# An attention loop with the scores of the next group made between value products and transposes

## The chip, the cores and the metric

The kernel runs on one core of a Trainium2 chip. The metric is device time in microseconds (us) of one execution; the lower, the better. The engines are called TensorE (PE in the rows, PEld its weight loads), VectorE (DVE), ScalarE (ACT), GpSimd (POOL) and SyncE (SP); each works through its own instructions in order and waits on semaphores for the others.

## The reference, cut to what matters

Two transformer-like layers on x of shape 4 x 256 x 128: attention in hyperbolic space and a mixture of experts, then a low-rank adapted block and a quantised feed-forward block. The change lies in the attention alone, with 16 heads of 8 values, 4 batch items of 256 tokens:

```python
q = _to_heads(plin(xm, w_q, b_q))
k = _to_heads(plin(xm, w_k, b_k))
v = _to_heads(plin(xm, w_v, b_v))
qt, kt, vt = (logmap0(q), logmap0(k), logmap0(v))
scores = jnp.einsum('bhqd,bhkd->bhqk', qt, kt) / math.sqrt(HD)
attn = jax.nn.softmax(scores, axis=-1)
out_h = expmap0(jnp.einsum('bhqk,bhkd->bhqd', attn, vt))
attn_out = plin(_from_heads(out_h), w_o, b_o)
...
x = x + _L0_ffn_ref(_L0_cond_ref(x, ...), ...)
x = x + _L1_ffn_ref(_L1_cond_ref(x, ...), ...)
```

## The kernel before

The program is one block with the instructions of each engine written out by hand, so the order in the code is the order on the engine. Attention runs over 16 groups (`NGRP`): a group is four heads of one batch item, and four groups make a batch item. For each group TensorE does four kinds of work:

- Two score units, `scores(2 * grp)` and `scores(2 * grp + 1)` (line 520). A unit is two heads: four matmuls of 32 rows by 256 columns, two for each half of the keys. The even unit of a group uses the row strips from 0 and 32, the odd one those from 64 and 96 (`r0`). A unit writes two of four PSUM banks, 0 and 1 or 2 and 3, so unit n waits until the exponential of unit n - 2 has read them (`exp_done`).
- Four q/k transposes, `qk_transposes(grp + 4)` (line 505), for a later batch item: sixteen calls in all, four per batch item, the first four ahead of the loop. All calls in the loop write one bank (4), so each waits for VectorE's copy of the call before (`qkT_copy`, line 1361). The first score unit of a batch item needs all four copies of that item.
- Two output transposes, `o_transposes(grp - 2)` (line 544), which turn the value product of two groups ago; VectorE copies them out into `o_acc` (`o_copy`, line 1370).
- The value product of the group before, `values(grp - 1)` (line 533): eight matmuls of 128 rows by 32 columns, each of which the trace records as two. It waits for that group's exponentials, and VectorE copies its result to `oT_sb` (`oT_copy`, line 1420).

ScalarE makes one exponential of 128 x 1024 for each score unit (line 927), in order, into a ring of four buffers (`pexp`). In the same queue it has two castings of q and k after units 1 and 3, and after unit 20 the squares of the outputs of the first two batch items (line 918), for which VectorE has to finish `head_outputs(0, 0)` (lines 1390 and 1391), placed at the end of group 9 of its own loop. That part needs `o_copy(7)`. Further parts of the first half of the heads follow in groups 11 to 14.

Behind the loop the last value product is copied, transposed and copied again, and the projection `w_o` and all later stages depend on it.

Of the kernel before, what the change touches and what calls it, by code (L numbers as in the profile page):

```python
# [49 lines left out]
def program(nc, a, out, cw_dram):  # L50
# [30 lines left out]
    with ctx:  # L81
# [5 lines left out]
        def sem(name):  # L87
            if name not in sems:
                sems[name] = ctx.enter_context(nc.semaphore(name))
            return sems[name]  # L90
# [176 lines left out]
        def qkT_bank(n):  # L267

            return 4 + n % 2 if n < 2 * TB else 4
# [164 lines left out]
        def _(pe):  # L434
# [61 lines left out]
            def qk_transposes(n):  # L496

                t, src = n // 2, (qs, ks)[n % 2]
                pe.wait_ge(sem(("qks_ready", "qks_second")[t // HT]), n % 2 + 1)
                if n >= 2 * TB:  # L500
                    pe.wait_ge(sem("qkT_ready"), n)
                elif n >= 2:
                    pe.wait_ge(sem("qkT_ready"), n - 1)
                for g in range(4):
                    m = T.transpose(PS[:, qkT_bank(n), g * P:(g + 1) * P],  # L505
                                    src[:, t, 4 * g:4 * g + 4, :, :].rearrange("p h c d -> p (h c d)"), ident[:, :])
                m.then_inc(sem("qkT_mm"), 1)
# [3 lines left out]
            def scores(n):  # L511
                b, g, pr = n // NU, (n % NU) // 2, n % 2
                if n % NU == 0:
                    pe.wait_ge(sem("qkT_ready"), 4 * (b + 1))
                if n >= 2:
                    pe.wait_ge(sem("exp_done"), n - 1)
                for kt in range(TB):
                    for j in range(2):
                        r0 = 32 * (2 * pr + j)
                        m = T.matmul(PS[:, 2 * (n % 2) + j, kt * S:(kt + 1) * S],  # L520
                                     qkT[r0:r0 + 32, b % 2, 1, g, kt * P:(kt + 1) * P],
                                     qkT[r0:r0 + 32, b % 2, 0, g, :], start=True, stop=True)
                m.then_inc(sem("scores_mm"), 1)

            def values(grp):
                b, g = grp // 4, grp % 4
                pe.wait_ge(sem("exp_done"), 2 * grp + 2)
                pe.wait_ge(sem(("vs_ready", "vs_second")[b // 2]), 1)
                if grp >= 2:
                    pe.wait_ge(sem("oT_copied"), grp - 1)  # L530
                for kt in range(TB):
                    for j in range(4):
                        m = T.matmul(PS[32 * j:32 * j + 32, 5 + grp % 2, 0:S],  # L533
                                     vs[:, b * TB + kt, 4 * g + j, :],
                                     pexp[:, (2 * grp + j // 2) % 4, (2 * (j % 2) + kt) * S:(2 * (j % 2) + kt + 1) * S],
                                     start=(kt == 0), stop=(kt == TB - 1))
                m.then_inc(sem("values_mm"), 1)

            def o_transposes(grp):
                pe.wait_ge(sem("oT_copied"), grp + 1)  # L540
                if grp >= 1:
                    pe.wait_ge(sem("o_copied"), grp)
                for i in range(TB):
                    m = T.transpose(PS[:, 7, (grp % 2) * S + i * P:(grp % 2) * S + (i + 1) * P],
                                    oT_sb[:, grp % 2, i * P:(i + 1) * P], ident[:, :])
                m.then_inc(sem("o_mm"), 1)
# [18 lines left out]
            for n in range(2 * TB):  # L565
                qk_transposes(n)
            NGRP = B * NU // 2
            for grp in range(NGRP):
                if grp == 0:
                    pe.wait_ge(sem("hcT_ready"), 1)  # L570
                scores(2 * grp)
                if grp == 0:
                    pe.wait_ge(sem("gates_ready"), 2)
                scores(2 * grp + 1)
                if grp + 4 < NGRP:
                    qk_transposes(grp + 4)
                if grp >= 2:
                    o_transposes(grp - 2)
                if grp >= 1:
                    values(grp - 1)  # L580
            values(NGRP - 1)
            o_transposes(NGRP - 2)
            o_transposes(NGRP - 1)

# [16 lines left out]
            m.then_inc(sem("foldT_mm"), 1)  # L601
            pe.wait_ge(sem("o_copied"), NGRP)
            pe.wait_ge(sem("wq_steps"), 9)
# [527 lines left out]
        def _(dve):  # L1131
# [223 lines left out]
            def qkT_copy(n):  # L1355

                b, i, k = n // (2 * TB), n // 2 % TB, n % 2
                dve.wait_ge(sem("qkT_mm"), n + 1)
                if n % (2 * TB) == 0 and b >= 2:
                    dve.wait_ge(sem("scores_mm"), NH // 2 * (b - 1))  # L1360
                V.tensor_copy(qkT[:, b % 2, k, :, i * P:(i + 1) * P],  # L1361
                              PS[:, qkT_bank(n), :].rearrange("p (g n) -> p g n", g=4)).then_inc(sem("qkT_ready"), 1)
# [3 lines left out]
            def o_copy(grp):  # L1366
                b, g = grp // 4, grp % 4
                dve.wait_ge(sem("o_mm"), grp + 1)
                for i in range(TB):
                    m = V.tensor_copy(o_acc[:, b * TB + i, 4 * g:4 * g + 4, :],  # L1370
                                      PS[:, 7, (grp % 2) * S + i * P:(grp % 2) * S + (i + 1) * P]
                                      .rearrange("p (h c) -> p h c", h=4)[:, :, 0:HD + 1])
                m.then_inc(sem("o_copied"), 1)
# [6 lines left out]
            NGRP = B * NU // 2  # L1380
# [35 lines left out]
            def oT_copy(grp):  # L1416
                dve.wait_ge(sem("values_mm"), grp + 1)
                if grp >= 2:
                    dve.wait_ge(sem("o_mm"), grp - 1)
                V.tensor_copy(oT_sb[:, grp % 2, :], PS[:, 5 + grp % 2, 0:S]).then_inc(sem("oT_copied"), 1)  # L1420
# [3 lines left out]
            def first_clamp(part):  # L1424

                r, n2, t, w = (st[:, i, 0:HT] for i in (14, 15, 16, 45))
                if part == 0:
                    rsqrt_guess(r, n2)
                    rsqrt_square(r, n2, t, A_MAX)
                else:  # L1430
                    rsqrt_quads(t, w, A_MAX)
                    rsqrt_finish(r, t, w, A_MAX)
                    step(V.tensor_scalar(r, r, 1.0, None, ALU.min))

            for grp in range(NGRP):

                if grp + 4 < NGRP:
                    qkT_copy(grp + 4)
                if grp >= 2:
                    o_copy(grp - 2)  # L1440
                if grp >= 1:
                    oT_copy(grp - 1)

                for part in HEADS_WITH.get(grp, ()):
                    head_outputs(0, part)
                if grp == NGRP - 2:
                    first_clamp(0)
                if grp == NGRP - 1:
                    first_clamp(1)
# [142 lines left out]
            grp = biased.rearrange("p (g e) -> p g e", e=EG)  # L1592
# [215 lines left out]
```

## Time and profile before

| | us |
|---|---|
| median of three runs | 362.03 (360.4 to 362.41) |
| the profiled execution | 362.59 |
| its span, first to last instruction | 360.5 |
| TensorE busy in the span | 309.3 (86%) |
| VectorE busy | 284.7 (79%) |
| ScalarE busy | 196.6 (55%) |
| attention loop, first score unit to last value product | 47.65 to 89.69 |

The profile gives busy times, and the trace gives for any stretch what each engine did and what it waited for. A matmul's length in the rows includes its way through the array, so consecutive matmuls overlap in the records; what a step costs TensorE is read from its start to the start of the next step. The granted clock of TensorE is given as a share of full speed: 0.50 or 1.00.

### The profile page before, as it was taken

How to read it: one execution, taken by the hardware profiler on the slowest of the kernel's cores; microseconds unless marked ns; L12 is line 12 of the kernel's file. 1: busy time of each engine (PE TensorE's matmuls, PEld its weight loads, DVE VectorE, ACT ScalarE, POOL GpSimd, SP SyncE). 2: the span in 40 equal slices, each digit the busy share in tenths (PEclk: the TensorE clock that was granted, in tenths of full speed). 3: DMA queues.
4: the chain of work that ended last, by engine and by line, in shares of the span. 5: the costliest groups of instructions: out<-in, count | busy, mean ns of one | idle time of the engine just before them, and what ended most of it. 6: DMA issues, size and time to landing. Idle time of an engine off the chain costs nothing.

```text
span 360.5 us, 5653 instructions
## 1 busy us (share of the span) xinstructions
PE 309.3 (86%) x1598; PEld 224.2 (62%) x1598; DVE 284.7 (79%) x769; ACT 196.6 (55%) x363; POOL 63.0 (17%) x65
## 2 busy tenths in 40 slices
PE   4888789999699781698999999999999998992655
PEld 3655546654499481544777888888888886530335
DVE  4989944567799759588689999998998998668991
ACT  2322666877454116751656576666666665359720
POOL 6000529300000000200022223222232240000200
PEclk9976558999995565589999999999999999997678
DMA  5700000000900000000499977777787620000001
GB/s 141 183 11 2 0 0 2 3 0 3 302 20 3 0 0 2 0 2 0 125 212 215 202 190 186 161 170 185 171 179 175 160 60 1 0 0 0 1 2 58
DMA packets 34468, 28.17 MB, mean 78 GB/s; under 512 B 20931, under 2 KB 30159, under 8 KB 34320
## 3 DMA queue, kind: packets, MB, share of 16 engines
q1 hardware_dynamic: 34448, 27.93, 32.7%
q8 instruction: 10, 0.16, 0.2%
q14 instruction: 10, 0.08, 0.1%
HBM read 27.13 MB, written 0.79 MB: 77 GB/s over the span
## 4 chain that ended last, share of the span: by engine, by line
PE 57%; DVE 24%; issue 9%; ACT 7%; DMA 1%; POOL 1%; DVEq 0%; POOLq 0%; ACTq 0%
PE PS L696 33%; PE PS L533 4%; PE PS L505 3%; PE PS L520 2%; PE PS L835 2%; DVE pmax L1684 2%; PE PS L486 2%; PE PS L818 2%; ACT pexp L927 1%; ACT SQ L945 1%; DMA xt<-in_x_dram 1%; DVE BIG L1352 1%; PE PS L822 1%; DVE qkv L1741 1%; PE PS L679 1%
## 5 line engine op out<-in xcount | busy, mean ns | idle before, releaser
L696 PE MATMUL PS<-hTs,wsplit 128*128 128x512 f32 x384 | 99.8, 395 | 0.2
L696 PEld LDWEIGHTS PS<-hTs,wsplit 128*128 128x128 f32 x384 | 71.5, 188 | 19.5 <-POOL wsplit L413 1.6
L413 POOL TENSOR_TENSOR wsplit<-BIG,wsplit 128x384 fp32r<-128x384 f32 x32 | 32.6, 1021 | 160.9 <-ACT wsplit L1038 114.8
L1008 ACT ACTIVATE SQ<-PS 128x512 f32<-128x512 f32 (+1 forms) x66 | 39.5, 599 | 35.0 <-PE PS L696 32.6
L696 PE MATMUL PS<-qkT,wsplit 128*128 128x512 f32 x192 | 55.3, 397 | 1.1 <-DVE qkT L1646 1.0
L1570 DVE TENSOR_TENSOR PS<-SQ,PS 128x512 f32<-128x512 f32 x62 | 43.0, 693 | 10.7 <-PE PS L696 5.5
L1015 ACT ACTIVATE qkT<-PS 128x512 fp32r<-128x512 f32 x62 | 37.1, 599 | 15.3 <-DVE PS L1652 15.0
L1646 DVE TENSOR_TENSOR qkT<-PS,qkT 128x512 fp32r<-128x512 f32 x62 | 42.6, 686 | 2.5 <-ACT qkT L1015 0.8
L1652 DVE TENSOR_TENSOR PS<-PS,BIG 128x512 f32<-128x512 f32 x62 | 42.8, 690 | 0.0
L696 PEld LDWEIGHTS PS<-qkT,wsplit 128*128 128x128 f32 x192 | 35.9, 188 | 10.1 <-DVE qkT L1646 1.9
L927 ACT ACTIVATE pexp<-PS 128x1024 f32<-128x1024 f32 x32 | 31.0, 1022 | 10.4 <-PE PS L520 10.3
L1361 DVE CAST qkT<-PS 128x512 fp32r<-128x512 f32 x16 | 11.1, 692 | 12.3 <-PE PS L505 12.2
L465 PE MATMUL PS<-ident,u 128*128 128x128 f32 x32 | 7.7, 396 | 13.5 <-DVE u L1527 9.9
L533 PE MATMUL PS<-pexp,BIG 128*32 128x256 f32 x256 | 18.2, 405 | 0.1
L1038 ACT ACTIVATE wsplit<-BIG 128x384 fp32r<-128x384 f32 x30 | 15.5, 517 | 1.4 <-DMA BIG<-in_L_ffn_We_down_dram 1.4
L634 PEld LDWEIGHTS PS<-hcT,BIG 128*128 128x128 f32 x64 | 15.3, 335 | 0.0
L634 PE MATMUL PS<-hcT,BIG 128*128 128x4 f32 x64 | 15.3, 377 | 0.0
L505 PE MATMUL PS<-ident,BIG 128*128 128x128 f32 x64 | 13.4, 350 | 2.1 <-DVE BIG L1352 2.1
L465 PEld LDWEIGHTS PS<-ident,u 128*128 128x128 f32 x32 | 5.1, 198 | 16.0 <-DVE u L1527 10.5
L520 PEld LDWEIGHTS PS<-qkT 32*128 32x128 f32 x128 | 8.2, 206 | 9.4 <-issue 4.1
L520 PE MATMUL PS<-qkT 32*128 32x256 f32 x128 | 12.6, 359 | 1.5 <-DVE qkT L1361 0.9
L801 PE MATMUL PS<-ident,gmx 128*128 128x128 f32 x5 | 1.7, 343 | 12.2 <-DVE gmx L1699 12.2
(342 smaller groups left out, 491.8 us busy)
## 6 DMA issues: line engine op xcount, KB each, us to landing
BIG<-cw_dram SPq DMA_DIRECT2D x60, 256.0 KB, 4.0
BIG<-in_L_cond_W_dram SPq DMA_DIRECT2D x1, 2048.0 KB, 8.8
BIG<-in_L_ffn_We_gate_dram SPq DMA_DIRECT2D x32, 64.0 KB, 3.4
BIG<-in_L_ffn_We_up_dram SPq DMA_DIRECT2D x32, 64.0 KB, 3.1
BIG<-in_L_ffn_We_down_dram SPq DMA_DIRECT2D x32, 64.0 KB, 2.9
xt<-in_x_dram SPq DMA_DIRECT2D x1, 512.0 KB, 4.0
out_dram<-pexp SPq DMA_DIRECT2D x2, 256.0 KB, 2.4
w_ada<-in_L_cond_w_ada_dram SPq DMA_DIRECT2D x1, 384.0 KB, 4.0
```

The lines of the kernel that those rows point to most:

```text
L413: G.tensor_tensor(wsplit[:, j, :, 1, :], ringw[:, j, :, :], wsplit[:, j, :, 0, :].bitcast(F32), ALU.subtract).then_inc(sem("w_split"), 1)
L505: m = T.transpose(PS[:, qkT_bank(n), g * P:(g + 1) * P], src[:, t, 4 * g:4 * g + 4, :, :].rearrange("p h c d -> p (h c d)"), ident[:, :])
L520: m = T.matmul(PS[:, 2 * (n % 2) + j, kt * S:(kt + 1) * S], qkT[r0:r0 + 32, b % 2, 1, g, kt * P:(kt + 1) * P], qkT[r0:r0 + 32, b % 2, 0, g ...
L533: m = T.matmul(PS[32 * j:32 * j + 32, 5 + grp % 2, 0:S], vs[:, b * TB + kt, 4 * g + j, :], pexp[:, (2 * grp + j // 2) % 4, (2 * (j % 2) + ...
L634: m = T.matmul(PS[:, 3, :].rearrange("p (k b r) -> p k b r", k=4, b=B)[:, k, :, r], w2v[:, k, :, r], hcT[:, :], start=True, stop=True)
L696: m = T.matmul(dst, w[:, cw_, 0:n], x[:, cx, :], start=(start and i == 0), stop=(stop and i == 2), skip_group_check=skip)
L927: A.activation(pexp[:, n % 4, :], PS[:, 2 * (n % 2):2 * (n % 2) + 2, :].rearrange("p a n -> p (a n)"), ACT.Exp, scale=1.0 / math.sqrt(HD)) ...
L1008: A.activation(sil[0:m, par, :], PS[0:m, par, :], ACT.Silu).then_inc(sem("silu_done"), 1)
L1015: A.activation(hsplit[:, slot, 0, :], mixed_home(par, first), ACT.Copy).then_inc(sem("hi_done"), 1)
L1570: V.tensor_tensor(dst, sil[0:m, par, :], PS[0:m, 2 + par, :], ALU.mult).then_inc(sem(done), 1)
L1646: V.tensor_tensor(hsplit[:, slot, 1, :], mixed_home(par, first), hsplit[:, slot, 0, :].bitcast(F32), ALU.subtract).then_inc(sem("lo_done"), 1)
L1652: V.tensor_tensor(mixed_home(par, first), tb[:, par, :] if first else PS[:, 6 + par, :], ringc[:, j, par * HALF:(par + 1) * HALF], ALU.mul ...
```

## The change

The loop is turned by one score unit. Unit 0 is made ahead of the loop. A group then opens with its odd unit, goes on with the value product of the group before, makes the even unit of the next group, and ends with q/k and output transposes. In the last group of each batch item (`grp % 4 == 3`) the q/k transposes stand right after the first unit instead, because the even unit that follows needs their copies. VectorE's copies are put in the matching order. The work itself is unchanged.

```diff
@@ -565,19 +565,21 @@
             for n in range(2 * TB):
                 qk_transposes(n)
             NGRP = B * NU // 2
+            pe.wait_ge(sem("hcT_ready"), 1)
+            scores(0)
+            pe.wait_ge(sem("gates_ready"), 2)
             for grp in range(NGRP):
-                if grp == 0:
-                    pe.wait_ge(sem("hcT_ready"), 1)
-                scores(2 * grp)
-                if grp == 0:
-                    pe.wait_ge(sem("gates_ready"), 2)
                 scores(2 * grp + 1)
-                if grp + 4 < NGRP:
+                if grp % 4 == 3 and grp + 4 < NGRP:
+                    qk_transposes(grp + 4)
+                if grp >= 1:
+                    values(grp - 1)
+                if grp + 1 < NGRP:
+                    scores(2 * grp + 2)
+                if grp % 4 != 3 and grp + 4 < NGRP:
                     qk_transposes(grp + 4)
                 if grp >= 2:
                     o_transposes(grp - 2)
-                if grp >= 1:
-                    values(grp - 1)
             values(NGRP - 1)
             o_transposes(NGRP - 2)
             o_transposes(NGRP - 1)
@@ -1434,12 +1436,14 @@
 
             for grp in range(NGRP):
 
-                if grp + 4 < NGRP:
+                if grp % 4 == 3 and grp + 4 < NGRP:
+                    qkT_copy(grp + 4)
+                if grp >= 1:
+                    oT_copy(grp - 1)
+                if grp % 4 != 3 and grp + 4 < NGRP:
                     qkT_copy(grp + 4)
                 if grp >= 2:
                     o_copy(grp - 2)
-                if grp >= 1:
-                    oT_copy(grp - 1)
 
                 for part in HEADS_WITH.get(grp, ()):
                     head_outputs(0, part)
```

On TensorE, group 4 of the kernel before and the start of group 5 (L520 score units, here two of them as eight matmuls; L505 q/k transposes; L544 output transposes; L533 value product):

```order
L520 MATMUL PS<-qkT 128x256 x8
L505 MATMUL PS<-ident,BIG 128x128 x4
L544 MATMUL PS<-ident,oT_sb 128x128 x2
L533 MATMUL PS<-pexp,BIG 32x256 x8
L520 MATMUL PS<-qkT 128x256 x8
```

The two units of a group are one piece. On TensorE now, group 3, the last of a batch item, and group 4:

```order
L520 MATMUL PS<-qkT 128x256 x4
L505 MATMUL PS<-ident,BIG 128x128 x4
L533 MATMUL PS<-pexp,BIG 32x256 x8
L520 MATMUL PS<-qkT 128x256 x4
L544 MATMUL PS<-ident,oT_sb 128x128 x2
L520 MATMUL PS<-qkT 128x256 x4
L533 MATMUL PS<-pexp,BIG 32x256 x8
L520 MATMUL PS<-qkT 128x256 x4
L505 MATMUL PS<-ident,BIG 128x128 x4
L544 MATMUL PS<-ident,oT_sb 128x128 x2
```

Each unit of four matmuls stands alone between steps of another kind. On VectorE before, groups 9 and 10 (L1361 copies q/k transposes, L1370 output transposes, L1420 the value product; L1390 and L1391 are the first part of the head outputs):

```order
L1361 CAST qkT<-PS 128x4x128
L1370 COPY o_acc<-PS 128x36 x2
L1420 COPY oT_sb<-PS 128x256
L1390 RECIPROCAL nh<-o_acc 128x64
L1391 TENSOR_TENSOR qkv<-o_acc,nh 128x512
L1361 CAST qkT<-PS 128x4x128
L1370 COPY o_acc<-PS 128x36 x2
L1420 COPY oT_sb<-PS 128x256
```

On VectorE now, the same groups (the lines are two further down, L1363 for L1361 and so on):

```order
L1422 COPY oT_sb<-PS 128x256
L1363 CAST qkT<-PS 128x4x128
L1372 COPY o_acc<-PS 128x36 x2
L1392 RECIPROCAL nh<-o_acc 128x64
L1393 TENSOR_TENSOR qkv<-o_acc,nh 128x512
L1422 COPY oT_sb<-PS 128x256
L1363 CAST qkT<-PS 128x4x128
L1372 COPY o_acc<-PS 128x36 x2
```

The copy of the value product comes first in a group, and the copy into `o_acc`, which the head outputs read, comes last.

## Rows read from the trace of the kernel before

**Rows 1.** Stretches: us, busy time (xinstructions) of each engine, granted clock, DMA share, GB/s

```profile
47.65:56.80 9.15, 8.97 (x62) 5.45 (x66) 3.07 (x7) 7.51 (x8) 4.96 (x3) 0.50 0.00 0
59.79:69.33 9.54, 9.54 (x125) 6.00 (x121) 5.28 (x16) 7.76 (x9) 6.44 (x7) 1.00 0.01 3
69.33:79.72 10.39, 10.03 (x126) 6.28 (x122) 6.40 (x18) 8.49 (x10) 0.00 (x0) 1.00 0.00 1
79.72:88.57 8.85, 8.53 (x108) 4.43 (x105) 6.66 (x29) 7.76 (x8) 0.00 (x0) 1.00 0.01 3
```

**Rows 2.** Timeline of TensorE, groups 4 and 5: start, us, what, [idle before]

```profile
59.79 0.78 PE L520 MATMUL PS<-qkT 32*128 32x256 f32 x8
60.50 0.66 PE L505 MATMUL PS<-ident,BIG 128*128 128x128 f32 x4
...
62.30 0.52 PE L520 MATMUL PS<-qkT 32*128 32x256 f32 x8
62.75 0.66 PE L505 MATMUL PS<-ident,BIG 128*128 128x128 f32 x4
...
63.55 1.07 PE L533 MATMUL PS<-pexp,BIG 128*32 128x256 f32 x16
64.56 0.78 PE L520 MATMUL PS<-qkT 32*128 32x256 f32 x8
```

**Rows 3.** Timeline of TensorE, parts of groups 11 and 12

```profile
77.48 0.50 PE L520 MATMUL PS<-qkT 32*128 32x256 f32 x4 [0.36 <-ACT pexp L927]
77.91 0.66 PE L505 MATMUL PS<-ident,BIG 128*128 128x128 f32 x4
...
80.33 0.44 PE L544 MATMUL PS<-ident,oT_sb 128*128 128x128 f32 x2
80.70 1.07 PE L533 MATMUL PS<-pexp,BIG 128*32 128x256 f32 x16
```

**Rows 4.** Waits from 59.79 to 69.33: us in total, times, longest

```profile
ACT pexp L927 <- PE PS L520: 1.8, 4, 0.6
```

**Rows 5.** Timeline of ScalarE in group 10

```profile
75.88 0.63 ACT L918 ACTIVATE SQ<-qkv 128x512 f32<-128x512 f32 x1 [0.21 <-DVE qkv L1391]
76.42 2.83 ACT L927 ACTIVATE pexp<-PS 128x1024 f32<-128x1024 f32 x3
```

**Rows 6.** Timeline of VectorE, from groups 9 and 11

```profile
74.58 0.54 DVE L1390 RECIPROCAL nh<-o_acc 128x64 f32<-128x64 f32 x1
75.16 0.69 DVE L1391 TENSOR_TENSOR qkv<-o_acc,nh 128x512 f32<-128x512 f32 x1
...
78.60 0.69 DVE L1361 CAST qkT<-PS 128x512 fp32r<-128x512 f32 x1 [1.43 <-PE PS L505]
79.21 0.29 DVE L1370 COPY o_acc<-PS 128x36 f32<-128x36 f32 x2
```

**Rows 7.** Chain that ended last, end of the loop: start, us, what

```profile
88.57 1.11 PE PS L533 x16
...
90.54 0.41 PE PS L544 x2
```

**Rows 8.** Timeline of TensorE, groups 1 to 3, up to the clock's rise

```profile
49.56 1.71 PE L520 MATMUL PS<-qkT 32*128 32x256 f32 x8
51.20 1.11 PE L505 MATMUL PS<-ident,BIG 128*128 128x128 f32 x4
52.24 1.94 PE L533 MATMUL PS<-pexp,BIG 128*32 128x256 f32 x16
54.11 0.81 PE L520 MATMUL PS<-qkT 32*128 32x256 f32 x8
54.84 1.11 PE L505 MATMUL PS<-ident,BIG 128*128 128x128 f32 x4
...
56.31 1.29 PE L533 MATMUL PS<-pexp,BIG 128*32 128x256 f32 x16
57.53 0.52 PE L520 MATMUL PS<-qkT 32*128 32x256 f32 x8
```

## The prediction

> **What bounds the kernel now.** The page's shares run over stages with different limits and say little about one loop, so I read the attention loop cut into stretches first [rows 1]. In the four groups from 59.79 to 69.33 us TensorE is busy for 9.54 of 9.54 us, ScalarE for 7.76 and VectorE for 5.28. The full row means busy in the records, which can hide a short wait, so I read the order of work on TensorE next [rows 2]. A group there starts with its two score units (eight matmuls in one piece), then six transposes, then the value product. Two lengths alternate: 59.79 to 62.30 and 62.30 to 64.56, that is 2.51 and 2.26 us. The difference lies in the score pair alone: 59.79 to 60.50 is 0.71 us, 62.30 to 62.75 is 0.45. In the long case the second unit waits for the exponential that still reads its two banks. So the loop before is bound by TensorE, with about 0.25 us of waiting on ScalarE in every second group; ScalarE for its part waited 1.8 us in these four groups for scores [rows 4]. Those waits are what a better order could win.
>
> The same rows price TensorE's steps at the full clock, from one start to the next start:
> - a pair of score units, back to back: 0.45 us (62.30 to 62.75);
> - a single score unit, when it stands apart: 0.43 us. At 77.48 the second unit starts after a wait and the transposes follow at 77.91 [rows 3];
> - four q/k transposes and two output transposes: 0.80 us (62.75 to 63.55); the two output transposes alone: 0.37 us (80.33 to 80.70) [rows 3]; so one transpose more is (0.80 - 0.37) / 4 = 0.11 us, and the four alone 0.80 - 2 x 0.11 = 0.58 us;
> - a value product: 1.01 us (63.55 to 64.56).
>
> The first two prices decide the case. A unit of four matmuls costs what eight cost, because the two units of a group use different row strips of the array (strips 0 and 1, strips 2 and 3 of `r0`) and overlap when nothing stands between them.
>
> **What the change does to a full-speed group.** It removes the waits and it parts the pair. An ordinary group becomes unit 0.43 + value product 1.01 + unit 0.43 + six transposes 0.80 = 2.67 us. Nothing on the other engines hides this: the two exponentials take 1.9 to 2.0 us, and each of them now finds its scores done, so ScalarE is not the limit and TensorE is. Two prices are not seen before: a unit followed by a value product, and transposes followed by a unit. I take for them what the unit and the transposes take ahead of another kind (0.43, 0.80 or 0.37), the nearest rows; the upper end is a rival below, a lower end under these I exclude, since each price holds only the matmuls' own pace and the change of kind.
>
> The last group of a batch has its q/k transposes between its first unit and the value product, since the next unit needs their copies: 0.43 + 0.58 + 1.01 + 0.43 + 0.37 = 2.82 us. It also gets a new wait. All q/k transposes in the loop share one bank, so these four wait for VectorE's copy of the four before. Those started 0.80 + 0.43 = 1.23 us earlier; their results stand after 0.66 us [rows 2], the copy takes 0.69 [rows 6], with 0.07 for two handoffs that is 1.42. The wait is 0.19 us. Behind it on TensorE stands everything; on VectorE the value copy is behind the q/k copy in this group, and nobody needs it early.
>
> **The sum by batches**, each against the same stretch before. I mark them by the start of the even score unit of groups 4, 8 and 12 (59.79, 69.33, 79.72) and of the last value product (88.57) [rows 1, 2, 3, 7].
>
> Groups 0 to 3, mostly at the granted clock of 0.50. Prices there [rows 8]: pair 54.11 to 54.84 = 0.73, so a lone unit 0.73 too; four transposes 51.20 to 52.24 = 1.04; value product 52.24 to 54.11 = 1.87, and 56.31 to 57.53 = 1.22 where the clock rises within it. The walk: units 0 and 1 still adjoin at 47.65; unit 2 waits for the first exponential until 49.56, as before, but the transposes that filled the wait now stand behind it. Then transposes at 50.29, unit 3 at 51.33, value product at 52.06, unit 4 at 53.93, transposes at 54.66, unit 5 at 55.70, value product at 56.43 (1.22), unit 6 at 57.65, six transposes at 58.08, unit 7 at 58.88, done at 59.31, the copy wait 0.19, transposes at 59.50, value product at 60.08, unit 8 at 61.09. Before it was 59.79: **+1.30**.
>
> Groups 4 to 7: from unit 8 on, 0.43 + 0.37 to end group 3, three groups of 2.67, then 0.43 + 0.19 + 0.58 + 1.01 to unit 16: 0.80 + 8.01 + 2.21 = 11.02, before 9.54: **+1.48**.
>
> Groups 8 to 11: again 11.02, before 10.39, which holds a stall: ScalarE's squares for the first half of the heads wait for VectorE, and the next exponential waits behind them (75.88, then 76.42 [rows 5]). The stall stays and moves. Now the output transposes of group 7 end group 9, so VectorE gets to them later: with unit 20 at t, the six transposes start at t + 0.43; the four are done at t + 1.09, their copy at t + 1.81, then two small copies of 0.3, the reciprocal 0.54 and the product 0.69 [rows 6] end near t + 3.25; the squares start at t + 3.3, the exponential 0.54 later, and it ends at t + 4.86. Unit 23 waits for it and starts at t + 4.9 instead of t + 2.67 + 1.23 = t + 3.9. That is 1.0, less the 0.19 of the copy wait, which falls into it: 11.02 + 0.81 - 10.39 = **+1.44**.
>
> Groups 12 to the last value product, without q/k transposes: 0.43 + 0.37, three groups of 0.43 + 1.01 + 0.43 + 0.37 = 2.24, then 0.43 + 1.01 + 0.37: 0.80 + 6.72 + 1.81 = 9.33, before 8.85, where ScalarE's unbroken exponentials set the pace in part (7.76 us of them in 8.85 [rows 1]): **+0.48**. The last exponential ends about 1.57 us after the last unit starts, before the 1.81, so it isn't waited for.
>
> Behind the last value product the order is unchanged: the chain goes from it to the last output transposes at 90.54 by VectorE's copies [rows 7], and no transfer or idle engine stands there to take up the delay. So it passes on in full. VectorE's new order in a group (value copy ahead of the q/k copy, output copies last) costs nothing but the stall already priced, under the cover of its idle time, 9.54 - 5.28 = 4.26 us in four groups [rows 1]; without that cover each q/k copy would add up to its 0.69.
>
> **Sum:** 1.30 + 1.48 + 1.44 + 0.48 = +4.70 us. The profiled execution took 362.59 us (its span 360.5 and 2.1 around it): 367.3. Against the median of the runs, 362.03, which is 0.56 below it: **366.7 us**.
>
> **Rivals.**
> *A. The waits set the pace, and parting the pair is free.* Then an ordinary group falls to 2.26 us, its length without a wait. Groups 4 to 11 win 4 x 0.25 = 1.0, half of the stall 0.4, the tail some 0.6: 360.0, faster. A score pair takes (0.45 + 0.71) / 2 = 0.58 us on the mean before, so it decides where a lone unit costs half of that, 0.29 us, or less. For it speaks ScalarE's wait of 1.8 us; against it the lone unit's 0.43 [rows 3]. 0.05.
> *B. The lone unit overlaps in part with its neighbours*, so that it costs about 0.29 plus little and the waits won pay for it: 362 to 363.5, within 0.5%. No row shows matmuls of two kinds side by side. 0.08.
> *C. Each change of kind costs more.* Before, a group has three (scores, transposes, values), after it four. The step from transposes to values shows the kind of price: the pair of output transposes takes 0.37 where two at 0.11 make 0.22, so up to 0.15 belongs to starting and changing over. With 0.1 more in each of 15 groups: +1.5, 368.2. 0.20. The Trainium skill has a rule for this, in "TensorEngine Tiling (Array Packing)", section Tiling Modes: changing the tiling mode, not just the tile, drains the array. By that rule rival C would hold, since scores, full-width transposes and values use three modes, and the sum would be 368.2; the trace agrees as far as it goes, with the up to 0.15 us of [rows 3] that the transposes' own pace doesn't explain, but no row shows the two changes that are new.
> *D. The clock rises later.* TensorE now idles for about 1.2 us ahead of 49.56, where transposes stood. The granted clock is 0.50 (1.2 GHz) up to 56.8 us and 1.00 (2.4 GHz) in the later stretches [rows 1], and the value product of 56.31 runs across the rise. If the rise comes 3.2 us later, that much work takes twice its time: +1.6, 368.3; if sooner by as much, 365.1, which my range holds. 0.08.
>
> **How the numbers follow.** Forecast 0.59 (365 to 367.9), C 0.20, D 0.08, B 0.08, A 0.05. The range leaves out A and B and a little at both ends: 364.2 to 369.5. Within 0.5% (1.8 us, about what a measurement of this kernel can tell from no change) is B: 0.08; faster is A: 0.05; slower takes the rest: 0.87.
>
> **What would show it.** In the changed kernel's order of work on TensorE an ordinary group at the full clock lasts 2.6 to 2.8 us, with lone units of four matmuls that are 0.43 apart from what follows; ScalarE's idle time in front of exponentials grows to about 0.7 us in a group; the squares of ScalarE are followed by a late unit 23; the last value product starts near 93.3. If groups last 2.3 us, the price of a lone unit was wrong. If the groups last 2.67 but the span grows by less than 3, something behind the loop took the delay up.

## The result: 5.8 us slower

The changed kernel took 367.88 us (median) against 362.07 of the kernel before; the ratio is 1.0165 (95% interval 1.0125 to 1.0205), so it is slower beyond the noise, by about 2% or a little less. One of its four executions, 374.0 us, ran in a slower state; it is counted in this median and left out of the ratio. The prediction was 366.7 us in a range of 364.2 to 369.5. The profiled execution took 367.85 us, its span is 365.8, so 5.3 more than before.

The loop in stretches, with the same marks as in [rows 1] (up to the clock's rise, then from unit 8, 16 and 24, to the last value product; us, busy time of TensorE, its weight loads, VectorE, ScalarE, GpSimd, granted clock, DMA share, GB/s):

```profile
47.47:57.70 10.23, 9.13 (x64) 5.12 (x64) 2.26 (x4) 7.71 (x8) 5.97 (x4) 0.50 0.00 0
61.47:72.56 11.09, 10.87 (x125) 6.57 (x121) 5.38 (x16) 8.09 (x8) 4.73 (x5) 1.00 0.01 1
72.56:84.44 11.88, 10.89 (x125) 6.57 (x121) 6.62 (x18) 8.38 (x9) 0.00 (x0) 1.00 0.01 2
84.44:93.74 9.30, 9.30 (x111) 5.04 (x107) 6.83 (x29) 7.75 (x8) 0.00 (x0) 1.00 0.01 3
```

Groups 4 to 7 take 11.09 us where they took 9.54, groups 8 to 11 take 11.88 for 10.39, the rest 9.30 for 8.85. From the first unit to unit 8 it is 61.47 - 47.47 = 14.00, before 12.14. Together the loop is 5.35 us longer. Behind its last value product follow 271.95 us in the profile before and 272.03 in this one, so the delay passes on.

What the groups are made of, on the timeline of TensorE (start, us, what; from group 5):

```profile
64.94 0.50 PE L520 MATMUL PS<-qkT 32*128 32x256 f32 x4
65.37 1.07 PE L533 MATMUL PS<-pexp,BIG 128*32 128x256 f32 x16
66.37 0.50 PE L520 MATMUL PS<-qkT 32*128 32x256 f32 x4
66.80 0.66 PE L505 MATMUL PS<-ident,BIG 128*128 128x128 f32 x4
67.30 0.38 PE L544 MATMUL PS<-ident,oT_sb 128*128 128x128 f32 x2
67.61 0.50 PE L520 MATMUL PS<-qkT 32*128 32x256 f32 x4
...
70.27 0.50 PE L520 MATMUL PS<-qkT 32*128 32x256 f32 x4
71.00 0.63 PE L505 MATMUL PS<-ident,BIG 128*128 128x128 f32 x4 [0.23 <-DVE qkT L1363]
...
81.05 0.38 PE L544 MATMUL PS<-ident,oT_sb 128*128 128x128 f32 x2
82.42 0.50 PE L520 MATMUL PS<-qkT 32*128 32x256 f32 x4 [0.99 <-ACT pexp L929]
```

These answer to [rows 2] and [rows 3]. A lone unit is 0.43 us ahead of a value product (64.94 to 65.37) and ahead of transposes (66.37 to 66.80), the value product 1.00, six transposes ahead of a unit 0.81; the group is 2.67 us long. No unit of an ordinary group waits for an exponential any more. In the last group of a batch item the transposes wait 0.23 us for VectorE's copy, and unit 23 waits 0.99 us for the exponential that stands behind ScalarE's squares. ScalarE's timeline there, against [rows 5]:

```profile
80.82 0.63 ACT L920 ACTIVATE SQ<-qkv 128x512 f32<-128x512 f32 x1 [1.80 <-DVE qkv L1393]
81.36 2.83 ACT L929 ACTIVATE pexp<-PS 128x1024 f32<-128x1024 f32 x3
```

The squares waited 0.21 us before and wait 1.80 now. ScalarE's waits for scores in the four groups [rows 4] grew as well:

```profile
ACT pexp L929 <- PE PS L520: 3.0, 7, 1.3
```

It idles because TensorE is slower. The slow part of the loop, which answers to [rows 8], differs from the walk in the prediction at one place:

```profile
55.50 0.79 PE L520 MATMUL PS<-qkT 32*128 32x256 f32 x4
56.22 1.80 PE L533 MATMUL PS<-pexp,BIG 128*32 128x256 f32 x16
57.95 0.50 PE L520 MATMUL PS<-qkT 32*128 32x256 f32 x4
```

The value product of 56.22 takes 1.73 us to the next start, where that of 56.31 took 1.22 before: the granted clock rose between 57.7 and 57.8 us here, and at 56.8 before.

### The profile page after: what moved, and what is told of

The parts are those of the page before. It is cut to its first block, busy times and chain, and to the rows that moved or that the text cites. A ratio compares the mean times of both kernels' runs of the same rounds, so it can differ in the third digit from the quotient of the medians.

```text
span 365.8 us, 5649 instructions
## 1 busy us (share of the span) xinstructions
PE 313.0 (86%) x1598; PEld 226.0 (62%) x1598; DVE 284.5 (78%) x769; ACT 197.8 (54%) x363; POOL 62.9 (17%) x65
## 4 chain that ended last, share of the span: by engine, by line
PE 55%; DVE 26%; issue 9%; ACT 7%; DMA 1%; POOL 1%; DVEq 0%; POOLq 0%; ACTq 0%
PE PS L698 31%; PE PS L533 4%; PE PS L520 4%; PE PS L505 3%; DVE pmax L1688 2%; PE PS L837 2%; PE PS L820 1%; ACT SQ L947 1%; ACT SQ L894 1%; DVE BIG L1354 1%; DMA xt<-in_x_dram 1%; DVE nh L1324 1%; PE PS L824 1%; DVE qkv L1745 1%; PE PS L681 1%
## 5 line engine op out<-in xcount | busy, mean ns | idle before, releaser
L1363 DVE CAST qkT<-PS 128x512 fp32r<-128x512 f32 x16 | 11.1, 692 | 11.7 <-PE PS L505 11.7
L520 PE MATMUL PS<-qkT 32*128 32x256 f32 x128 | 17.0, 359 | 3.0 <-ACT pexp L929 2.1
L533 PE MATMUL PS<-pexp,BIG 128*32 128x256 f32 x256 | 18.7, 414 | 0.0
L520 PEld LDWEIGHTS PS<-qkT 32*128 32x128 f32 x128 | 10.2, 206 | 13.0 <-issue 7.6
L1422 DVE COPY oT_sb<-PS 128x256 f32<-128x256 f32 x16 | 6.8, 425 | 10.3 <-PE PS L533 10.2
L505 PE MATMUL PS<-ident,BIG 128*128 128x128 f32 x64 | 12.9, 340 | 0.9 <-DVE BIG L1354 0.4
```

Of the source, the lines that this page charges most:

```text
L505: m = T.transpose(PS[:, qkT_bank(n), g * P:(g + 1) * P], src[:, t, 4 * g:4 * g + 4, :, :].rearrange("p h c d -> p (h c d)"), ident[:, :])
L520: m = T.matmul(PS[:, 2 * (n % 2) + j, kt * S:(kt + 1) * S], qkT[r0:r0 + 32, b % 2, 1, g, kt * P:(kt + 1) * P], qkT[r0:r0 + 32, b % 2, 0, g ...
L533: m = T.matmul(PS[32 * j:32 * j + 32, 5 + grp % 2, 0:S], vs[:, b * TB + kt, 4 * g + j, :], pexp[:, (2 * grp + j // 2) % 4, (2 * (j % 2) + ...
```

## Experiments

The kernel before had medians of 361.24 beside the first four kernels, on one chip, and 362.02 beside the next three, on another; ratios are each against its own. In the loop I compare the stretch from unit 16 to the last value product, which always runs at the full clock: 19.24 us in all three profiles of the kernel before, 21.18 in all four of the changed one.

**The same strips for both units.** In the kernel before:

```diff
-                        r0 = 32 * (2 * pr + j)
+                        r0 = 32 * j
```

> The kernel before, with its order, but the odd score unit of each group uses the row strips of the even one. It leaves out the scores of the odd units' heads and computes those of the even unit twice, so its output is another; the work of every engine stays the same in size. Theory (a parted pair loses the overlap of two units on different strips): the pair can't overlap either when it is adjacent, and costs 0.22 x 3 + 0.21 = 0.87 us instead of 0.45 or 0.71; a group at the full clock lasts 0.87 + 0.80 + 1.01 = 2.68 us; in all +3 to +4.5 us against the kernel before, about 366. Rival (the cost of the change is its order: drains between kinds, copies, the stall at the squares): no order is changed here, so 362, within 0.5%.

Measured: 364.43 us, ratio 1.008 (1.005 to 1.011). The timeline of TensorE, from group 5 to 6:

```profile
67.21 0.73 PE L520 MATMUL PS<-qkT 32*128 32x256 f32 x8
67.88 0.66 PE L505 MATMUL PS<-ident,BIG 128*128 128x128 f32 x4
68.37 0.38 PE L544 MATMUL PS<-ident,oT_sb 128*128 128x128 f32 x2
68.68 1.07 PE L533 MATMUL PS<-pexp,BIG 128*32 128x256 f32 x16
69.68 0.74 PE L520 MATMUL PS<-qkT 32*128 32x256 f32 x8
```

The pair costs 0.67 us (67.21 to 67.88), not the 0.87 that I expected, and the group 2.47. In the trace the eight matmuls of that pair start two by two at 67.21, 67.43, 67.55 and 67.67, so no wait for an exponential hides in it; only the first step takes 0.22 us, the further ones 0.12, where I had put 0.22 for each. So the loss in the changed kernel, 2 x 0.43 - 0.45 = 0.41 us for a parted pair, has two halves: 0.67 - 0.45 = 0.22 is the overlap of units on different strips, and 0.86 - 0.67 = 0.19 is what a second piece pays for its own start and change of kind. The rival that puts all of it down to the order of work falls, since no order is changed here and the pair is longer; the theory that puts all of it down to the strips falls too.

In whole groups the parting is the larger part: the groups of the kernel before last (2.51 + 2.26) / 2 = 2.39 us on the mean, those here 2.47, those of the changed kernel 2.67. The stretch at the full clock is 19.47 us, only 0.23 longer than before, since the shorter waits of the units pay for most of the longer pairs. So that the median came out 3.2 us longer, within my +3 to +4.5, was in good part luck. In this profile most of the growth lies ahead of unit 8: 62.11 - 46.97 = 15.14 us instead of 12.14, at half clock from 48.9 us on, with the rise only between 62.4 and 62.5, and with pairs of 1.15 us there (53.14 to 54.29) instead of 0.73.

**The pair put together again in the turned loop.** In the changed kernel:

```diff
                 scores(2 * grp + 1)
+                if grp % 4 != 3:
+                    scores(2 * grp + 2)
...
-                if grp + 1 < NGRP:
+                if grp % 4 == 3 and grp + 1 < NGRP:
                     scores(2 * grp + 2)
```

> The changed kernel, with the even unit moved up right behind the odd one in all groups but the last of each batch item, where it has to wait for the copies. The loop stays turned by one unit, and VectorE's order stays the changed one. Theory: nine groups at the full clock get the overlap back and lose 0.16 to 0.41 us each, about 2.5 us, and up to 1 us in the slow groups: 364.4 to 365.4, and groups of 2.25 to 2.5 us in the timeline. Rival (the turned loop or VectorE's new order costs by itself): the time stays at 367 to 368.

Measured: 370.26 us, ratio 1.0242 (1.022 to 1.0263). The gain that I expected isn't there: the stretch at the full clock is 22.96 us, against 21.18 in the changed kernel. Timelines of TensorE and ScalarE:

```profile
64.93 0.97 PE L520 MATMUL PS<-qkT 32*128 32x256 f32 x8
65.83 1.07 PE L533 MATMUL PS<-pexp,BIG 128*32 128x256 f32 x16
66.83 0.66 PE L505 MATMUL PS<-ident,BIG 128*128 128x128 f32 x4
67.32 0.38 PE L544 MATMUL PS<-ident,oT_sb 128*128 128x128 f32 x2
67.63 0.97 PE L520 MATMUL PS<-qkT 32*128 32x256 f32 x8
...
64.32 2.17 ACT L931 ACTIVATE pexp<-PS 128x1024 f32<-128x1024 f32 x2 [0.77 <-PE PS L533]
67.02 2.17 ACT L931 ACTIVATE pexp<-PS 128x1024 f32<-128x1024 f32 x2 [0.53 <-PE PS L533]
```

The pair takes 0.90 us (64.93 to 65.83): the second unit starts only when the first is through. ScalarE's row names the reason. The exponential of the even unit waits for a value product (L533), since it goes into the buffer that this product reads, one of four; the product now stands behind the pair. So the next pair's even unit comes late, and the group stays at 2.70 us. I had overlooked that wait; in the changed kernel the value product comes ahead of the even unit, and the wait is hidden.

**The same with six buffers.** To the kernel above:

```diff
-                if n >= 4:
-                    act.wait_ge(sem("values_mm"), (n - 4) // 2 + 1)
-                A.activation(pexp[:, n % 4, :], ...
+                if n >= 6:
+                    act.wait_ge(sem("values_mm"), (n - 6) // 2 + 1)
+                A.activation(exp_home(n), ...
```

`exp_home` takes the fifth and sixth buffer from `hTs`, which the kernel before first writes at 150.0 us, far behind the loop.

> The kernel with the pair rejoined in the turned loop, with six buffers for the exponentials instead of four. With four, the exponential of the pair's second unit had to wait for the value product, which stands behind the pair. Theory (that wait, not the turned loop, kept the rejoined pair as slow as the parted one): groups with an adjoining pair fall from 2.70 to 2.25 to 2.5 us, twelve of them, about 3 us less than with four buffers: 366 to 367 on the same clock. Rival (the turned loop is slow by itself, by its order of copies or its fourth change of kind): 370, with groups of 2.7 us.

Measured: 367.5 us, ratio 1.016 (1.0135 to 1.0186). The timeline of TensorE:

```profile
64.89 0.51 PE L525 MATMUL PS<-qkT 32*128 32x256 f32 x8
65.34 1.07 PE L538 MATMUL PS<-pexp,BIG 128*32 128x256 f32 x16
...
67.14 0.78 PE L525 MATMUL PS<-qkT 32*128 32x256 f32 x8
67.86 1.07 PE L538 MATMUL PS<-hTs,BIG 128*32 128x256 f32 x16
...
69.66 0.50 PE L525 MATMUL PS<-qkT 32*128 32x256 f32 x4
...
71.95 0.50 PE L525 MATMUL PS<-qkT 32*128 32x256 f32 x4
72.38 0.44 PE L549 MATMUL PS<-ident,oT_sb 128*128 128x128 f32 x2
72.75 0.50 PE L525 MATMUL PS<-qkT 32*128 32x256 f32 x4
73.57 0.50 PE L525 MATMUL PS<-qkT 32*128 32x256 f32 x4 [0.32 <-ACT hTs L936]
```

The two groups with a free pair last 2.25 and 2.52 us (64.89, 67.14, 69.66), as in the kernel before: within such a group the turned loop and VectorE's new order cost nothing by themselves, and the missing buffer was the cause above. But only two groups of a batch item gain. At its edge the units are parted again, and the pair's second half waits for its exponential (0.32 at 73.57). So the stretch at the full clock is 21.41 us, against 22.96 with four buffers and 21.18 in the changed kernel, and my "twelve groups, about 3 us" missed what the edges give back. (The medians differ by 2.8 us, but were taken on two chips, and with different moments of the clock's rise.)

**The squares later.** In the changed kernel:

```diff
-                if n == B * NH // 2 - 12:
+                if n == B * NH // 2 - 10:
                     head_squares(0)
```

> The changed kernel, with ScalarE's squares behind unit 22 instead of unit 20. Theory (the squares wait for VectorE and hold the next exponential, and unit 23 waits 0.99 us for it): that wait goes, the copy wait of 0.2 us returns in group 11, so -0.8 us: 367.1. Rival (the stall is made good later by ScalarE's slack): 367.9.

Measured: 369.09 us, ratio 1.0202 (1.0178 to 1.0227). The time of the whole says nothing for the theory, as the clock rose between 62.9 and 63.0 us in this profile, 5 us later than in the first of the changed kernel. The stretch at the full clock does: 20.39 us instead of 21.18, which is -0.79 where -0.8 was expected. The stall term of the sum is confirmed there, not in the time of the whole, and the rival, that ScalarE's slack makes the stall good, falls.

**The first wait filled.** In the changed kernel:

```diff
-                if grp % 4 == 3 and grp + 4 < NGRP:
+                if (grp == 0 or grp % 4 == 3) and grp + 4 < NGRP:
                     qk_transposes(grp + 4)
...
-                if grp % 4 != 3 and grp + 4 < NGRP:
+                if grp > 0 and grp % 4 != 3 and grp + 4 < NGRP:
                     qk_transposes(grp + 4)
```

> The changed kernel, with the q/k transposes of group 0 ahead of unit 2, where the kernel before had them. TensorE's idle 1.10 us before unit 2 is filled. Theory: the work behind comes 0.8 us sooner at half clock, which is worth 0.4 us once the clock has risen: 367.5. Rival (the idle time puts off the clock's rise): the rise comes up to 3 us sooner than the 57.8 us of the changed kernel, and the time falls by 1 to 2 us.

Measured: 369.37 us, ratio 1.0207 (1.0179 to 1.0234). The first value product starts 51.06 - 47.52 = 3.54 us behind the first unit, in the changed kernel 4.40, so the idle time is indeed won. The clock didn't come sooner, though. The two stretches ahead of and behind its rise:

```profile
49.42:63.40 13.98, 13.86 (x88) 7.64 (x90) 3.96 (x9) 8.56 (x9) 11.21 (x9) 0.50 0.01 1
63.50:66.00 2.50, 2.50 (x31) 1.35 (x30) 0.84 (x4) 1.94 (x2) 2.33 (x3) 1.00 0.00 0
```

TensorE was busy for 13.86 of 13.98 us, without the idle time, and still at 0.50. So the idle time ahead of unit 2 isn't what puts the rise off; and the kernel of the rejoined pair, which has that idle time, had the rise between 56.7 and 56.8.

**The changed kernel once more,** beside other kernels of this study, without an edit.

> The changed kernel itself, once more, beside the other runs of this study on the same chip. Its attention loop takes the same steps as in the first profile; where the clock's rise comes within the loop may differ. If it rises near 57.8 us again: 367 to 368; if near 63 us, as in two kernels with parted units: 369 to 370.

Measured: 368.51 us, ratio 1.0193 (1.0157 to 1.0229). Its clock rose between 59.6 and 59.7 us, at neither of the two places that I had named, and the median lies between the two times. The full-clock stretch is 21.18 us again, to the hundredth.

**The kernel before, with two waits taken out.** The squares behind unit 22, and in the last four groups:

```diff
-                if grp >= 2:
+                if grp >= 2 and grp + 4 < NGRP:
                     o_transposes(grp - 2)
                 if grp >= 1:
                     values(grp - 1)
+                if grp + 4 >= NGRP:
+                    o_transposes(grp - 2)
```

> The kernel before, with ScalarE's squares behind unit 22 instead of unit 20, and in the last four groups the output transposes behind the value product instead of ahead of it (VectorE's copies likewise). Theory: the stall in groups 10 and 11 (0.85 us) goes for the most part, and the wait of the output transposes for VectorE's copy (0.2 to 0.3 us in all) too: -0.7 to -1.1 us against the kernel before. Rival (ScalarE's exponentials bound the end of the loop anyway): within 0.3 us of the kernel before.

Measured: 361.38 us, ratio 0.9993 (0.997 to 1.0016): not told apart from the kernel before. Its stretch at the full clock is 18.74 us, 0.50 less than 19.24: groups 8 to 11 lose 0.85 of the stall, the end gives 0.36 back. So the theory's first part holds and its second doesn't, and what is left is too little for the medians. For the end the rival holds, as the last value product now waits for ScalarE:

```profile
86.88 1.07 PE L533 MATMUL PS<-pexp,BIG 128*32 128x256 f32 x16 [0.47 <-ACT pexp L929]
```

**Four more profiles, for the clock.** The two kernels without an edit.

> The kernel before, one more profile. Theory (the moment of the clock's rise in the loop differs from one execution to the next, whatever the order): the rise comes anywhere from 53 to 64 us. Rival (adjoining pairs bring it sooner): 56 to 58 us, as in the first profile.

> The kernel before, a third profile. Theory and rival as for the second: 53 to 64 us against 56 to 58. The stretch from unit 16 to the last value product lasts 19.2 us.

> The changed kernel, one more profile. Theory: the rise comes anywhere from 53 to 64 us. Rival (parted units put it off): 60 to 64 us. In either case the stretch from unit 16 to the last value product, at the full clock, lasts 21.2 us, as in the first profile.

> The changed kernel, a fourth profile. Theory and rival as for the third: 53 to 64 us against 60 to 64.

Measured, one execution each: 362.67 and 360.48 us for the kernel before, 367.9 and 369.12 for the changed one. Stretches ahead of the rise and behind it, in the third profile of the kernel before:

```profile
49.33:54.20 4.87, 4.75 (x32) 2.63 (x36) 1.55 (x3) 4.58 (x5) 2.60 (x2) 0.50 0.00 0
54.40:57.00 2.60, 2.60 (x38) 1.64 (x30) 1.36 (x5) 2.08 (x3) 2.60 (x2) 1.00 0.00 0
```

in the fourth of the changed kernel:

```profile
49.57:60.10 10.53, 10.53 (x65) 6.21 (x66) 2.23 (x4) 7.61 (x8) 8.02 (x6) 0.50 0.00 0
60.30:62.00 1.70, 1.57 (x18) 1.01 (x20) 1.08 (x4) 1.02 (x1) 1.61 (x2) 1.00 0.00 0
```

and in the third of the changed kernel, where the loop opened at the full clock and fell back to half:

```profile
46.91:48.70 1.79, 0.69 (x10) 0.48 (x12) 0.45 (x1) 1.25 (x2) 0.00 (x0) 1.00 0.00 0
48.80:59.00 10.20, 10.20 (x66) 5.77 (x64) 2.32 (x5) 7.38 (x8) 7.95 (x6) 0.50 0.00 0
```

Three more profiles open so, those of the same strips, the six buffers and the two waits taken out; the clock fell back between 48.8 and 50.5 us. The rise in the table and in the text is the later one, in the loop.

| profile | rise of the clock, us | first unit to unit 16, us | unit 16 to last value product, us |
|---|---|---|---|
| before | 56.7 to 56.9 | 21.68 | 19.24 |
| before, second | 56.7 to 56.9 | 21.56 | 19.24 |
| before, third | 54.2 to 54.4 | 20.96 | 19.24 |
| changed | 57.7 to 57.8 | 25.09 | 21.18 |
| changed, once more | 59.6 to 59.7 | 25.86 | 21.18 |
| changed, third | 59.0 to 59.1 | 25.49 | 21.18 |
| changed, fourth | 60.1 to 60.3 | 25.97 | 21.18 |

The moment differs from one execution to the next with either order, which the theory said. All four of the changed kernel lie behind all three of the kernel before, but in three of four cases ahead of the 60 to 64 us that the rival named. The other kernels sort the same way. In the six profiles of kernels that put the two units of a group side by side on different strips (the kernel before three times and with the two waits taken out, the rejoined pair with four and six buffers) the rise came between 53.6 and 57.3 us; in the seven with parted units or with both on the same strips, between 57.7 and 63.5. The kernel with the same strips has the order of the kernel before and the rise at 62.4 to 62.5, so a changed order isn't needed for a late rise. That is one profile, and why the clock rises when it does stays open.

Not tried: units of one key half and four heads on all four strips, so that a lone unit would use all of them. The four PSUM banks for scores would have to be shared out anew, and no run shows whether that can be done or what it gains.

## Why the prediction was right, and where it wasn't

- *TensorE bounds the loop, and the waits on ScalarE are small.* Right. The waits of the score units went, as intended, and the loop became longer.
- *A lone unit costs 0.43 us and a group 2.67.* Right to the hundredth (64.94 to 67.61). The reason was half of it: I put the loss down to the overlap of strips alone. With both units on one strip pair an adjoining pair still takes only 0.67, so 0.22 us of the loss is overlap and 0.19 the second start and change of kind.
- *The copy wait, 0.19 us:* 0.23. *The stall at the squares, 1.0 us later than without:* 0.99, and -0.79 when it was taken out.
- *Groups 4 to 7, +1.48; 8 to 11, +1.44; the end, +0.48:* measured 11.09 - 9.54 = +1.55, +1.49 and +0.45.
- *Groups 0 to 3, +1.30:* measured 14.00 - 12.14 = +1.86 in the first profile. This is the term of the sum that was mis-sized. I let the clock rise within the same value product as before; it rose 1 us later, and that product took 1.73 instead of 1.22, which is 0.51 of the missing 0.56. In the further profiles of the changed kernel it rose later still, at 59.0 to 60.3, and the stretch took 14.40 to 14.89 us, against 11.42 to 12.14 in the three of the kernel before. Why it rose later is not shown.
- *From 367.3 for the profiled execution to 366.7 for the median.* The profiled execution took 367.85, which is 0.55 more than the sum, as much as the term above missed. The further 0.6 up to the median of 367.88 is the step of 0.56 us that I took over from the kernel before, whose profiled execution lay that far above its median; that of the changed kernel doesn't (367.85 and 367.88).
- *Behind the loop all of it passes on.* Right within what one execution differs from the next: 271.95 us before and 272.03 after in the first profiles, 270.78 to 271.96 and 272.03 to 272.46 in all seven. That the first two agree to 0.1 us is in part luck.
- *Rival C, each change of kind costs more.* It didn't come: unit to value product costs what unit to transposes costs, and transposes to unit 0.81 where transposes to values are 0.80. The rule of the Trainium skill in "TensorEngine Tiling (Array Packing)", section Tiling Modes, that a change of the tiling mode drains the array, still bears on the case. The trace agrees with it as far as the 0.19 us of the second piece go, which hold its start and its change of kind together. My 0.43 already held them; I counted them twice when I made a rival of them.
- *Rival D, the clock rises later.* It did, by 1 to 3.5 us after the 56.8 of the first profile, at a chance of 0.08 that was too small; the median of 367.88 lies nearer to its 368.3 than to my 366.7. But the cause that I named, the idle time ahead of unit 2, is refuted by the kernel that fills it.
- *Rivals A and B* fell with the price of the lone unit.

## What to carry to other kernels

A wait of 0.25 us in every second group looks like the thing to remove, but the price of the order that removes it is read from the same rows: see how long a small piece takes alone, up to the start of the next kind of work, and not only in the place where it runs beside its like. Small matmuls on different row strips are worth keeping together, both for the overlap and for the start and change of kind that they share. And when a step is moved, look at which buffer its consumer writes: the rejoined pair lost all of its gain to a ring of four buffers, for which the order before had never waited in the loop.

## What the runs showed of the hardware

The clock's rise wasn't where I had it. With the same work, TensorE got its full clock at 54.3 us in one execution and at 56.8 in two others; in the kernel with the first wait filled it had been busy for 13.86 of 13.98 us and was still granted half. At the full clock, in contrast, the stretch from unit 16 to the last value product repeats to the hundredth of a microsecond, 19.24 us in three profiles and 21.18 in four. So small changes in such a loop are better read from a stretch at the full clock than from the time of the whole: in the three profiles of the kernel before, first unit to unit 16 moved by 0.7 us (20.96 to 21.68) with the rise, and what follows the last value product by 1.2 (270.78 to 271.96).
